# Two semaphores in turn for the scatter of token rows, each scatter waiting for the last but one

### What does this kernel compute?

```python
def _moe_forward(x, Wfc_s, bfc_s, Wproj_s, bproj_s, Wr, Wfc, bfc, Wproj, bproj):
    Bb, Tt, C = x.shape
    xf = x.reshape(Bb * Tt, C)
    N = Bb * Tt
    shared = new_gelu(xf @ Wfc_s + bfc_s) @ Wproj_s + bproj_s
    logits = xf @ Wr
    probs = jax.nn.softmax(logits, axis=-1)
    topk_p, topk_i = jax.lax.top_k(probs, TOP_K)
    topk_p = topk_p / jnp.sum(topk_p, axis=-1, keepdims=True)
    gate = jnp.zeros((N, N_EXPERTS), dtype=xf.dtype)
    gate = gate.at[jnp.arange(N)[:, None], topk_i].add(topk_p)
    routed = jnp.zeros_like(xf)
    for e in range(N_EXPERTS):
        h = new_gelu(xf @ Wfc[e] + bfc[e]) @ Wproj[e] + bproj[e]
        routed = routed + h * gate[:, e:e + 1]
    return (shared + routed).reshape(Bb, Tt, C)

x = x + _layernorm(_L0_attn_ref(_layernorm(x), ...))
x = x + _layernorm(_L0_ffn_ref(_layernorm(x), ...))
```

### What does the change do?

The number of scatters in flight is held at two. Scatter n adds to semaphore n mod 2, and, from the third on, GpSimd waits before scatter n until scatter n - 2 has landed. SyncE waits for both semaphores in full where it waited for one. The scatters, their order and all other work stay as they are.

```diff
@@ -58,6 +58,7 @@
     NW = 6
     NO = 4
+    RING = 2
     RE = B * T
...
-        dispatched = sem("dispatched")
+        dispatched = [sem(f"dispatched{r}") for r in range(RING)]
...
-            sp.wait_ge(dispatched, 16 * 2 * NB)
+            for r in range(RING):
+                sp.wait_ge(dispatched[r], 16 * 2 * NB // RING)
             for i in range(NW - 2):
                 load_rows(i)
...
                     for t in range(QB * b, QB * (b + 1)):
+                        n = B * QB * b + QB * i + t - QB * b
+                        if n >= RING:
+                            pool.wait_ge(dispatched[n % RING], 16 * (n // RING))
                         pool.indirect_dma_start(rows_dram, bass.IndirectOffsetOnAxis(slot_u[i][:, t:t + 1], 0),
-                                                rows[i][:, t, :], None).then_inc(dispatched, 16)
+                                                rows[i][:, t, :], None).then_inc(dispatched[n % RING], 16)
```

### Where does the old version spend its time?

The page is one execution under the profiler, slowest core; times in us unless marked ns, Lnnn a source line. Parts: engine busy times, 40 slices in busy tenths (PEclk is TensorE's granted clock), DMA queues, the critical chain, the costliest instruction groups (busy, mean ns, idle before and its releaser), DMA issues.

```text
span 769.5 us, 17201 instructions
## 1 busy us (share of the span) xinstructions
PE 689.3 (90%) x4466; PEld 612.4 (80%) x4466; DVE 624.8 (81%) x1663; ACT 554.2 (72%) x1305; POOL 334.0 (43%) x417
## 2 busy tenths in 40 slices
PE   4976999999999999999999999999986758899930
PEld 4856888888888888888888888888876646899920
DVE  5765888888898888988888888888878676688836
ACT  2455888888888888888788887888872345699813
POOL 2538743333434334343243443434325276155544
PEclk9998999999999999999999999999998669899975
DMA  8694645536455363643546445464420044899823
GB/s 300 225 306 99 159 107 131 140 78 158 95 154 140 68 165 85 167 128 80 151 85 168 125 97 140 95 154 111 111 87 1 12 140 180 257 378 400 296 87 111
DMA packets 82050, 114.85 MB, mean 149 GB/s; under 512 B 42496, under 2 KB 59392, under 8 KB 79584
## 3 DMA queue, kind: packets, MB, share of 16 engines
q1 hardware_dynamic: 79232, 108.71, 50.3%
q0 software_dynamic: 2496, 5.15, 1.9%
q10 hardware_dynamic: 288, 0.59, 0.3%
HBM read 48.32 MB, written 32.56 MB: 105 GB/s over the span
## 4 chain that ended last, share of the span: by engine, by line
PE 78%; POOL 5%; issue 5%; DMA 5%; DVE 4%; SPq 1%; ACT 1%; ACTq 0%; POOLq 0%
PE out_ps L1513 17%; PE score_ps L1480 17%; PE trans_ps L1495 16%; PE shared_ps L1527 7%; POOL rows_scratch L739 3%; PE shared_ps L1388 2%; PE score_ps L1388 2%; PE score_ps L1389 2%; PE score_ps L1390 2%; PE shared_ps L1390 2%; PE shared_ps L1389 2%; PE out_ps L1429 1%; PE trans_ps L1390 1%; PE trans_ps L1388 1%; PE trans_ps L1389 1%
## 5 line engine op out<-in xcount | busy, mean ns | idle before, releaser
L832 ACT ACTIVATE probs<-score_ps,row_min 128x128 f32<-128x128 f32 (+7 forms) x256 | 190.2, 743 | 54.1 <-DVE row_min L1088 53.8
L853 ACT ACTIVATE pT_hi<-trans_ps 128x512 fp32r<-128x512 f32 (+3 forms) x384 | 185.3, 492 | 45.8 <-PE trans_ps L1495 34.1
L1088 DVE CUSTOM_DVE_ANT_0 score_ps<-score_ps,bias 128x128 f32<-128x128 f32 (+7 forms) x256 | 194.7, 761 | 27.2 <-PE score_ps L1480 24.1
L1101 DVE TENSOR_TENSOR pT_lo<-trans_ps,pT_hi 128x512 fp32r<-128x512 f32 (+3 forms) x384 | 201.7, 552 | 17.8 <-ACT pT_hi L853 17.7
L1495 PE MATMUL trans_ps<-ident,probs 128*128 128x128 f32 x1152 | 190.8, 275 | 3.3 <-DVE pT_lo L1101 1.8
L1480 PE MATMUL score_ps<-k_hl,q_hl 128*128 128x512 f32 (+2 forms) x768 | 182.8, 352 | 7.3 <-DMA k_hl<-k_hl 5.7
L640 POOL TENSOR_TENSOR acc<-acc,head_out 128x512 f32<-128x512 f32 x64 | 83.1, 1298 | 221.2 <-DVE head_out L1121 221.1
L1495 PEld LDWEIGHTS trans_ps<-ident,probs 128*128 128x128 f32 x1152 | 137.3, 141 | 27.5 <-DVE pT_lo L1101 11.9
L1513 PE MATMUL out_ps<-pT_hi,v_hl 128*128 128x512 f32 (+2 forms) x384 | 156.9, 410 | 1.1 <-DVE pT_lo L1101 1.1
L1480 PEld LDWEIGHTS score_ps<-k_hl,q_hl 128*128 128x128 f32 x768 | 134.7, 189 | 27.7 <-DMA k_hl<-k_hl 5.9
L1513 PE MATMUL out_ps<-pT_lo,v_hl 128*128 128x512 f32 (+2 forms) x384 | 133.3, 347 | 0.0
(11 more groups left out here) (252 smaller groups left out, 1167.6 us busy)
## 6 DMA issues: line engine op xcount, KB each, us to landing
q_hl<-k_hl SPq DMA_DIRECT2D x64, 256.0 KB, 3.7
k_hl<-k_hl SPq DMA_DIRECT2D x32, 512.0 KB, 4.4
v_raw<-v_scratch SPq DMA_DIRECT2D x32, 256.0 KB, 4.6
split_scratch<-normed_rows SPq DMA_DIRECT2D x16, 512.0 KB, 5.3
k_hl<-split_scratch SPq DMA_DIRECT2D x16, 512.0 KB, 5.5
rows_scratch<-wv SPq DMA_DIRECT2D x16, 455.0 KB, 6.4
v_scratch<-probs SPq DMA_DIRECT2D x12, 512.0 KB, 4.9
normed_rows<-in_W_halves SPq DMA_DIRECT2D x16, 256.0 KB, 4.0
```

The costliest lines, as they stand in the source:

```text
L832: act.activation(probs[s % 4][:, 0:n], scores_of(s % QB)[:, 0:n], ACT.Exp, bias=row_min[:, s:s + 1], scale=-1.0, accum_out=row_sum[:, s:s ...
L853: act.activation(pT_hi[c][:, CH * g:CH * g + m, q * P:(q + 1) * P], trans_ps[k % 2][:, 0:m * P].rearrange("p (m q) -> p m q", q=P), ACT.Co ...
L1088: dve.tensor_tensor_reduce(out=ps, in0=ps, in1=bias_b[b][:, T - n:T], scale=1.0, scalar=3e38, op0=ALU.add, op1=ALU.min, accum_out=row_min[ ...
L1101: dve.tensor_tensor(pT_lo[c][dst], trans_ps[k % 2][:, 0:m * P].rearrange("p (m q) -> p m q", q=P), pT_hi[c][dst], ALU.subtract).then_inc(p ...
```

### What were the times without the change?

| | |
|---|---|
| time, median of 3 runs | 772.23 us (772.05 to 774.22) |
| the profiled execution | 771.22 us, span 769.5 us |
| busy share: PE, DVE, ACT, POOL | 90%, 81%, 72%, 43% |
| mean granted TensorE clock | 0.953 of full speed |
| share of the chain of waits in scatters to the table | 3% |

### What was predicted before the run?

GpSimd's issuing of 32 scatters was taken to bound the kernel. A quiet price of 1.1 us plus 4.9 us beside the weight loads, about 6 us, took 772.2 to 778 us, with a range of 773.5 to 784.

### What happened to the run time?

The kernel now needs 1.4% more time.

With at most two scatters in flight the kernel takes 782.6 us, the median of 9 runs (781.17 to 787.75), against 772.14 us before (10 runs): a ratio of 1.0136, interval 1.0114 to 1.0158, or 10.5 us slower. The profiled execution took 782.28 us, with a span of 780.5 us, 11.0 us more than before, and a granted TensorE clock of 0.946 on average, where before had 0.953.

A forecast was written before the change was run, and what follows sets the result against it.

The forecast's parts named there:

- What bounds the stretch: From 610.8 to 650.8 us: GpSimd's issuing of 32 scatters, one every 1.26 us, bounds the kernel; stretching moves its end equally.
- The price where nothing else uses the DMA engines: About 20 scatters on a quiet chip: 2.63 us for two instead of 2.52, costing 1.1 us.
- The price beside the weight loads: About 630 to 642 us: landing estimated at 4 us, 3.9 scatters pushed out behind, costing 4.9 us.
- The alternative that was named with it: Beside the weight loads: with 6 us of landing, the loss would be about 7.2 us.
- the other one: Beside the weight loads: with 3 us of landing, the loss would be 2.3 us.
- Nothing is given back later: After the scatters: the halt gives back none of the about 6 us, as the next weight loads follow the last scatter.
- The way to the other side: Beside the weight loads: fewer scatter packets, loads end sooner, no issue stalls, about 769.5 us; faster by over 0.3%: chance 0.04.
- The sum 1.1 + 4.9: Over all scatters: quiet price plus price beside the weight loads, about 6 us, from 772.2 to 778 us.

### Why was the prediction right in its direction, and 4.6 us short?

The main cause: beside the weight loads of the first four tiles a scatter takes up to 5.8 us to land instead of 2.3, and with only two in flight GpSimd can't issue the next ones meanwhile. Two stalls, of 3.35 and 4.28 us against a usual gap of 0.30, make 7.0 of the 9.7 us by which the 32 scatters stretched, and tile work waits for the last of them. With only those two waits kept the kernel took 778.74 us, against 772.02 without any wait. With all thirty waits but no weight load beside the scatters, the waits cost 2.1 us (786.78 against 784.72 us). With all waits but on the scatter eight before, nothing was lost (772.92 against 772.02 us).

- **What bounds the stretch.** It was said that GpSimd's issuing of the scatters, one every 1.26 us, is on the path, so that any stretching moves the end by as much. Right: the last scatter started 9.6 us later, the first row load 9.6 us later, and the kernel ended 10.5 us later by the medians.
- **The price where nothing else uses the DMA engines.** 1.1 us was said, from 2.33 us of landing and 0.30 us of gap, for 20 scatters. With the weight loads moved behind all scatters, the waits cost 2.1 us of time, by four runs of each that overlap, and 2.5 us of stretching, in one execution of each: about twice what was said. The steady part was cheaper than said: landings take 2.27 us, and a scatter starts 0.27 us after, so that a pair takes 2.54 us against 2.52. The rest is in single events. At the first scatter of each new group of eight GpSimd started 0.76 to 0.80 us after the landing instead of 0.27, and the three gaps there make 1.2 of the 2.5 us. Longer issues make 0.5 us, and landings of 2.4 to 2.7 us instead of 2.27 most of what is left. At a new group other waits stand ahead of the scatter in GpSimd's program; that they are the cause is read from the code, and was not tested apart.
- **The price beside the weight loads.** This is the step that missed. The landing was estimated at 4 us, since no row of before had it, which made 4.9 us of loss. The two landings that ended the stalls measured 5.8 and 5.7 us, and the stalls cost 7.0 us, of which 0.5 us is the later start at a new group. The mechanism held and the term was too small: with 5.75 us of landing the same sum gives 7.0 us (a pair takes 6.05 us, so 12 us hold 4.0 scatters instead of 9.5, and 5.5 x 1.26 = 7.0). The alternative that was named with it, 6 us of landing for about 7.2 us of loss, is close to what happened; the other one, 3 us of landing, gives 2.8 us by this sum and not the 2.3 that was said. The trace of the kernel before did show the delay, though not as a landing time: from 628.2 to 631.9 us, beside the first loads, no packet of the scatters' queue was moved, although the first packets of the scatters started at 627.54 and 629.23 us were due 1.5 us after their starts.
- **Nothing is given back later.** Right. In the one profiled execution after, the stretch from the first row load to the end even took 1.4 us more than in that of before (117.1 against 115.7 us). A single execution of each can't say whether that is the change, since the runs of one kernel lie up to 6.6 us apart; it stays open. The granted clock doesn't explain it where most of the tile work runs: in the 55.2 us from 5.3 us after the last scatter's start it was 0.94 of full speed in both, with TensorE busy for 54.1 and 54.2 us.
- **The way to the other side.** It was that fewer scatter packets beside the weight loads would let both end sooner, without long issues. Half as many scatters ran beside the loads, six instead of twelve, but the loads gained next to nothing: their last 4096-byte packet ended at 641.7 us instead of 641.9. And the issues stayed as they were or grew: the longest took 1.46 us against 1.39, and 1.12 to 1.19 us is seen three times more.

The sum 1.1 + 4.9 becomes, by the trace after, 2.7 + 7.0 = 9.7 us of stretching, where 2.7 is all that is not in the two stalls. That accounts for all but 0.8 us of the 10.5.

The Trainium skill bears on this in two places. Its page "DMA: Bandwidth & Descriptors", section "Queues, rings and completion order", says that each DMA engine takes turns between the queues that have work for it, a whole packet at a time. The trace agrees in that the scatters and the weight loads are on different queues, and that the scatters' packets got in between, late. But a scatter was passed over for long: from 635.0 us, when the first packet of the scatter started at 633.47 us was due, to 637.5 us the engines moved 401 packets of the loads and none of its own. Whether that was one turn or something else ahead of its packets, no run here shows. Its page "Perfetto Trace Analysis", section "DMA Instruction — SWDGE (GPSIMD)", says that the recorded end of such a DMA is the end of building descriptors and not of moving data. The trace agrees: the instruction has 0.96 us in its row, and its landing came 2.27 us after its start where nothing else used the DMA engines and 5.70 us beside the loads.

### What carries over to other kernels?

A limit on the transfers in flight is to be held against the slowest landing, by (limit x issue period): here 8 x 1.26 = 10.1 us against landings of up to 6.5 was free, 4 x 1.26 = 5.0 us against up to 6.7 cost 1.8 us, and 2 x 1.26 = 2.5 us against 2.3 to 5.8 cost 10.5 us. Size the limit by the landing time beside the heaviest traffic that runs at the same time, and not by the quiet one, from which 1.1 us was expected for two in flight. Where the trace lists no landing time, as in the kernel before, count the packets of the transfers' own queue in short windows behind their starts: there, 3.7 us without one show that the quiet figure doesn't hold.

### What did the runs show of the hardware?

- With other loads at 344 to 421 GB/s and nine tenths of DMA busy share, a scatter of 128 rows of 520 bytes landed 4.5 to 5.8 us after its start with two in flight, up to 2.5 times the quiet 2.27 us, though it is small. Most of the time is lost ahead of its packets: of the scatter that took 5.70 us the first one moved 4.15 us after its start, of a quiet one 1.5 us after. What held it back was not found.
- The number of scatters in flight hardly mattered for this: the longest landing was 5.8 and 6.2 us in two kernels with two in flight beside the loads, 6.7 us with up to four and 6.5 us with up to eight.
- 24 waits of GpSimd that found their semaphore already there left the period of issue at 1.26 us and the time within 0.1% (interval -0.1% to +0.3%). A wait that did block let the scatter start 0.27 us after the landing, about the gap of 0.30 us that stands between scatters anyway.
- In all these kernels a few issues take 1.1 to 1.5 us instead of 0.96, with and without waits and weight loads beside them. What makes them long was not found.
